# Row-tiled first attention: maxima begun two head pairs ahead, a third buffer of exponentials, scores built from key differences

## The chip, the cores and the metric

The kernel is one program that all eight cores of a Trainium2 chip run at once. Each core has a tensor engine (PE, with its weight loads shown as PEld), a vector engine (DVE), a scalar engine (ACT), GpSimd (POOL) and a queue engine (SP) that issues the DMAs. The metric is the device time of the slowest core in microseconds. Each core computes the first attention and everything behind it on its own; nothing is exchanged.

## The reference

Four batches of 1024 tokens with 128 features pass four layers, each `x = x + layernorm(layer(layernorm(x)))`. The first layer is the long one: causal attention with 16 heads of 64 features and rotary embedding.

```python
q, k, v = x @ wq.T, x @ wk.T, x @ wv.T          # 4 x 1024 x (16 heads * 64)
q, k = rotary(q), rotary(k)
scores = q @ k.T / 8, causal mask
out = softmax(scores) @ v @ wo.T
```

Behind it come a gated feed-forward layer, a second attention over 256-token rows with 16 heads of 8 features, and a mixture-of-experts layer. Inputs and outputs are fp32.

## The kernel before, in words

The first attention runs over 32 **pairs** of heads (`PAIRS` = 8 a batch, `ALL` = 32). A pair's two heads lie on partitions 0 to 63 and 64 to 127, and their products go to the two halves of PE's rows at once: matmuls come in twos, one for each head. A pair passes these stages:

- `project` (L435) gives queries and keys in four products (two halves `c` of 512 tokens each), into the two banks of the PSUM tile `ms`. DVE's `turn` applies the rotary table in twelve operations: four multiplications out of PSUM (`extra<-ms,area`), four shuffles, four additions. The results are `qs` and `ks`.
- Queries and keys are split into a high part (fp32r, ACT `high_part`, `QH`, `KH`) and a low part (DVE `query_low_parts`, POOL `key_low_parts`), so that three fast products stand for one exact one.
- The softmax needs each query's maximum ahead of the scores. `max_visit` (L456) computes approximate scores with one product, queries on the partitions, in nine **visits** (`VISITS`) of up to 512 keys and two heads, each with one or two query tiles, into `ms`. DVE reduces each visit (L1355, `mx<-ms`) and frees `ms` by it. `maxima` (L472) transposes the results, ACT negates them (`mrows`), and two DMAs spread them into a row of `MR`.
- `scores` (L491) computes one **unit** (key tile `kt`, query half `c`; 12 units a pair) in the PSUM tile `st`: three products and a fourth, `ones_row` times `MR`, that subtracts the maxima; then mask products on the diagonal (L494, L497). ACT takes the exponential (L935) into one of two buffers `p0`.
- `weigh` (L513) multiplies by the values into `av`, for each unit. POOL's `add_keys` (L1128, L1129, L1135) adds the exponentials of the key tiles up; `sum_keys` (L527) sums that over the partitions at the pair's end, DVE inverts the sums, two DMAs through memory spread them, and `scale_out` multiplies the output.

Each engine runs its own list in order, and the order is written out by hand. `pair(g)` on PE has eight steps `kt`: in a step, PE computes the scores of key tile `kt + 1`, visits for pair `g + 1` as `VISITS_IN_STEP` says (all nine in steps 1 to 5), and weighs tile `kt`. Values of the next pair follow in step 4, its maxima in step 5 and the projections of pair `g + 2` in steps 5 to 7. PSUM is full: `st` has four banks, `av` two, `ms` two. `take` and `take_pair` make PE wait until the last reader of a bank of `ms` is through. `exponentials` waits until the buffer that it overwrites has been weighed and added up. Two pairs in each batch but the first also carry `project_out` (L540), the output product of the batch before, and one pair in the batches but the last the tokens of the next.

## Time and profile before

| | before |
|---|---|
| median of 3 runs | 1877.56 us (1875.61 to 1880.27) |
| profiled execution, its own time | 1882.89 us |
| its span, slowest core (0) | 1881.1 us |
| PE, DVE, ACT, POOL busy | 81%, 57%, 34%, 40% of the span |
| first attention, pairs | about 50 to 1411 us of the span |

The span is the time from a core's first to its last instruction. Busy shares are averages over stages: the first attention takes three quarters of the span. A busy PE is not PE at its peak, since matmuls are pipelined and their ends are modelled. Where rows merge several instructions, the start is the first one's, and the time is that of the whole row.

### The profile page before, as it was taken

What the parts mean: (1) busy time and instruction counts of PE and PEld (TensorE: products, weight loads), DVE (VectorE), ACT (ScalarE), POOL (GpSimd) and SP (SyncE); (2) the same over time, 40 slices, a digit from 0 to 9 for tenths busy, and PEclk for the clock granted to TensorE, in tenths of its full rate; (3) what the DMA queues carried; (4) which work ended last, traced back from release to release, by engine and by line L of the source; (5) the groups of instructions that cost most, each with busy time, mean ns of one, the idle gap of its engine ahead of it and who ended that gap; (6) DMA issues with size and microseconds to landing.
All of it is one profiled execution on the core that took longest, in us unless ns stands there. A gap on an engine that the chain in (4) does not pass through costs nothing.

```text
span 1881.1 us, 28512 instructions; the slowest of 8 cores (1862.2 to 1881.1 us)
## 1 busy us (share of the span) xinstructions
PE 1524.0 (81%) x11208; PEld 862.3 (46%) x11208; DVE 1080.4 (57%) x1954; ACT 637.6 (34%) x886; POOL 755.7 (40%) x396
## 2 busy tenths in 40 slices
PE   4888888888888888888888888888887867889577
PEld 2444444444554444455444445454445543455245
DVE  5555565566556665555665665556534786755432
ACT  1343333333223433322333333323331223566322
POOL 1445454444444445544454444444561343432000
PEclk7899899999889999999899999889998987899878
DMA  3000000000000000000000000000010300000000
GB/s 93 5 17 20 17 17 17 18 24 22 17 6 23 22 20 17 17 17 17 17 17 18 21 24 20 14 17 18 16 36 12 125 1 1 1 1 2 1 1 6
DMA packets 19972, 36.41 MB, mean 19 GB/s; under 512 B 3904, under 2 KB 13824, under 8 KB 19456
## 3 DMA queue, kind: packets, MB, share of 16 engines
q1 hardware_dynamic: 19840, 34.59, 6.4%
q8 instruction: 90, 1.47, 0.3%
q14 instruction: 42, 0.34, 0.1%
HBM read 33.50 MB, written 0.52 MB: 18 GB/s over the span
## 4 chain that ended last, share of the span: by engine, by line
PE 48%; DVE 25%; POOL 11%; issue 8%; ACT 6%; DMA 1%; DVEq 0%; ACTq 0%; POOLq 0%
DVE mx L1355 13%; PE st L491 9%; PE ms L435 8%; POOL area L1129 7%; PE ms L456 6%; PE av L513 4%; PE ms L443 3%; PE ms L540 3%; ACT area L935 3%; DVE area L1277 2%; DVE area L1252 2%; PE ms L720 2%; PE st L829 2%; DVE extra L1325 2%; POOL rstd L1114 2%
## 5 line engine op out<-in xcount | busy, mean ns | idle before, releaser
L1355 DVE TENSOR_REDUCE mx<-ms 128x2 f32<-128x1024 f32 (+1 forms) x376 | 351.7, 956 | 444.3 <-PE ms L464 245.0
L1135 POOL TENSOR_TENSOR area<-area 128x1536 f32<-128x1536 f32 (+2 forms) x192 | 402.2, 2095 | 380.6 <-ACT area L935 371.0
L935 ACT ACTIVATE area<-st 128x1024 f32<-128x1024 f32 (+3 forms) x384 | 305.5, 808 | 661.9 <-PE st L497 403.9
L491 PE MATMUL st<-parts 64*128 64x512 f32 (+3 forms) x2304 | 314.3, 376 | 70.5 <-ACT area L935 68.8
L513 PE MATMUL av<-area 128*64 128x512 f32 (+3 forms) x1536 | 322.5, 529 | 0.4 <-ACT area L935 0.4
L491 PEld LDWEIGHTS st<-parts 64*128 64x128 f32 x2304 | 187.2, 190 | 205.2 <-issue 106.1
L456 PE MATMUL ms<-parts 64*128 64x512 f32 (+1 forms) x752 | 160.6, 431 | 101.3 <-DVE mx L1355 73.1
L1252 DVE TENSOR_TENSOR extra<-ms,area 128x1024 f32<-128x1024 f32 x128 | 155.1, 1221 | 85.1 <-PE ms L435 84.6
L1114 POOL TENSOR_TENSOR rstd<-var,neghalf 128x8 f32<-128x8 f32 (+3 forms) x34 | 49.7, 1463 | 380.2 <-DVE var L1269 380.1
L435 PE MATMUL ms<-xT,w 128*128 128x512 f32 x256 | 176.0, 803 | 2.4 <-ACT xT L886 1.7
L456 PEld LDWEIGHTS ms<-parts 64*128 64x128 f32 x752 | 82.8, 195 | 204.3 <-DVE mx L1355 157.9
L491 PE MATMUL st<-parts,ones_row 64*128 64x512 f32 (+3 forms) x768 | 138.5, 350 | 0.0
L513 PEld LDWEIGHTS av<-area 128*64 128x64 f32 x1536 | 89.2, 142 | 103.2 <-issue 83.8
L1129 POOL TENSOR_TENSOR area<-area 128x1792 f32<-128x1792 f32 x32 | 127.6, 3989 | 0.0
L1128 POOL COPY area<-area 128x256 f32<-128x256 f32 x32 | 20.5, 641 | 240.8 <-ACT area L935 240.8
L886 ACT ACTIVATE area<-ms 128x512 f32<-128x512 f32 (+1 forms) x100 | 59.4, 595 | 163.7 <-PE ms L443 103.3
L1542 DVE TENSOR_REDUCE mx<-ms 128x1 f32<-128x512 f32 x128 | 85.4, 688 | 34.7 <-PE ms L720 33.9
L1325 DVE STREAM_SHUFFLE extra<-extra 128x512 f32<-128x512 f32 x128 | 88.4, 740 | 0.0
L1120 POOL TENSOR_TENSOR parts<-area,parts 128x1024 fp32r<-128x1024 f32 x32 | 75.9, 2371 | 17.5 <-ACT parts L886 17.5
L1252 DVE TENSOR_TENSOR area<-extra 128x512 f32<-128x512 f32 x128 | 81.8, 682 | 0.0
L443 PEld LDWEIGHTS ms<-w,xT 128*128 128x128 f32 x512 | 60.2, 193 | 46.8 <-issue 46.7
L443 PE MATMUL ms<-w,xT 128*128 128x128 f32 x512 | 65.6, 282 | 19.5 <-DVE mx L1355 17.0
(170 smaller groups left out, 2009.4 us busy)
## 6 DMA issues: line engine op xcount, KB each, us to landing
area<-inverse SPq DMA_DIRECT2D x64, 256.0 KB, 3.9
area<-wmoe SPq DMA_DIRECT2D x8, 514.0 KB, 12.2
w<-wl SPq DMA_DIRECT2D x32, 128.0 KB, 2.1
w<-wl SPq DMA_DIRECT2D x32, 64.0 KB, 1.8
sum_rows<-area SPq DMA_DIRECT2D x128, 2.0 KB
area<-late SPq DMA_DIRECT2D x1, 1622.5 KB, 8.5
x_all<-x_in SPq DMA_DIRECT2D x1, 1536.0 KB, 14.8
area<-rope SPq DMA_DIRECT2D x1, 1024.0 KB, 10.8
```

The source lines that it names most:

```text
L435: nc.tensor.matmul(take(j % 2), w0[:, kind, :], xT[:, batch_of(g) % 2, c * CH:(c + 1) * CH], start=True, stop=True).then_inc(full_dve, 1)
L443: mm = nc.tensor.matmul(to[:, i * P:(i + 1) * P], xT[:, batch_of(g) % 2, (4 * k + i) * P:(4 * k + i + 1) * P], w0[:, 2, :], start=True, st ...
L456: last[h] = nc.tensor.matmul(to[:, h, off:off + width], QH[u][r, i * P:(i + 1) * P], KH[u][r, c * CH:c * CH + width], start=True, stop=True)
L491: last[h] = nc.tensor.matmul(st_pair[c][:, h, a - c * CH:CH], k[r], q[r, a:z], start=(n == 0), stop=(n == 3))
L513: mm = nc.tensor.matmul(av[h * C0:(h + 1) * C0, a:z], v0[:, g % 2, kt, h * C0:(h + 1) * C0], p0[:, kt % 2, h, a:z], start=(kt == 0), stop= ...
L935: nc.scalar.activation(p0[:, kt % 2, :, a:z], st_pair[c][:, :, a - c * CH:CH], ACT.Exp, scale=SCALE0).then_inc(exps, 1)
L1114: nc.gpsimd.tensor_tensor(rstd[:, 0:n], var[:, 0:n], neghalf[:].broadcast_to([P, n]), ALU.pow).then_inc(rstd_ready, 1)
L1129: done = nc.gpsimd.tensor_tensor(psum_keys[:, :, P:T], p0[:, 0, :, P:T], p0[:, 1, :, P:T], ALU.add)
L1135: done = nc.gpsimd.tensor_tensor(psum_keys[:, :, cols], psum_keys[:, :, cols], p0[:, kt % 2, :, cols], ALU.add)
L1252: return nc.vector.tensor_tensor(dst, a, b, op)
L1325: nc.vector.stream_shuffle(turned[:, j % 2, 1], turned[:, j % 2, 1], SWAP).then_inc(dve_own, own.up())
L1355: last = nc.vector.tensor_reduce(columns[:, c, :, k], source[:, :, off:off + width], AX.X, ALU.max)
```

## The change

- **Maxima**: five of the nine visits (`EARLY_VISITS`) are computed for pair `g + 2`, in steps 4 to 6, and four for pair `g + 1`, in steps 0 to 3. Visits 0, 1 and 3 (`ON_SCORES`) go to `st`'s banks of half 0, which hold no scores from key tile 4 on.
- **Exponentials**: `SPARE` = 3 buffers, so that a tile's exponential waits for the tile three before it.
- **Key differences**: the scores of a key tile are left in `st`, and the next tile's products add the difference of its keys to those 128 before. `dk` is that difference (POOL `key_differences`), `DH` and `DL` its high and low parts (ACT `high_differences`, POOL `key_low_parts`). The maxima are subtracted by `ones_row` for tile 0 only. `dk` lies in the place of `qs`.
- **Order**: half 1 comes ahead of half 0; `sum_keys` of a pair stands in step 0 of the next; projections of pair `g + 2`'s keys stand in steps 0 and 1, those of pair `g + 3`'s queries at the end of step 7; `scale_out` is one pair behind in place of two; DVE's `turn` is spread among the visits; the SP list is reordered to match. Before the first pair, PE now also computes five visits of pair 1 and two projections of pair 2.

```diff
-UNITS = [(kt, c) for kt in range(TILES) for c in range(kt // 4, CHUNKS)]
+UNITS = [(kt, c) for kt in range(TILES) for c in ((1, 0) if kt < 4 else (1,))]
...
-VISITS_IN_STEP = {1: (0, 0, 1), 2: (1, 0, 1), 3: (1, 0, 1), 4: (1, 0, 1), 5: (1, 0, 1)}
-TURN_MAXIMA, VALUES_AT = 5, 4
+EARLY_VISITS = 5
+VISITS_BEFORE = {4: (0,), 5: (1,), 6: (3,)}
+VISITS_BEHIND = {0: (5,), 1: (6,), 2: (7,), 3: (8,), 5: (2,), 6: (4,)}
+ON_SCORES = (0, 1, 3)
+VALUES_AT, TURN_MAXIMA, TURN_X = 4, 4, 2
 TURN_ORDER = [(0, 0), (0, 1), (1, 0), (1, 1), (2, 0), (2, 1), (0, 2), (0, 3), (1, 2), (1, 3), (2, 2), (2, 3)]
-PROJECT_IN_STEP = {5: (0, 2), 6: (2, 3), 7: (3, 4)}
-HIGH_AFTER = {(0, 1): 0, (1, 0): 1}
-HIGH_PARTS = 2
+KEYS_IN_STEP = {0: 2, 1: 3}
+SPARE = 3
...
-        QH, QL, KH, KL, MR = ([parts[:, 2 * n + u, :] for u in range(2)] for n in range(5))
+        QH, QL = ([ops0[:, 3 * n + u, :] for u in range(3)] for n in range(2))
+        KH, DH, DL = ([ops0[:, 6 + 2 * n + u, :] for u in range(2)] for n in range(3))
+        MR = ops0[:, 12, :]
...
+        p0 = [p_area[:, 0], p_area[:, 1], p_more[:, 0]]
...
+        dk = qs
...
+            sp.wait_ge(rope_done, 2 * CHUNKS)
+            load_wqk0(1)
+            sp.wait_ge(values_ready, 2)
+            load_wv0(1)
+            max_rows(0)
+            sp.wait_ge(rope_done, 2 * 2 * CHUNKS)
+            load_wqk0(2)
+            for g in range(ALL):
                 if g > 0:
                     sums_to_rows(g - 1)
+                if g + 3 < ALL:
+                    sp.wait_ge(rope_done, 2 * CHUNKS * (g + 3))
+                    load_wqk0(g + 3)
+                if g > 0:
+                    spread_inverses(g - 1)
                 if g + 2 < ALL:
-                    sp.wait_ge(rope_done, 2 * CHUNKS * (g + 2))
-                    load_wqk0(g + 2)
                     sp.wait_ge(values_ready, 2 * (g + 2))
                     load_wv0(g + 2)
                 if g + 1 < ALL:
                     max_rows(g + 1)
-                if g > 0:
-                    spread_inverses(g - 1)
...
+                if n in ON_SCORES:
+                    before = [m for m in ON_SCORES if m < n]
+                    if before:
+                        pe.wait_ge(max_free, visits_before(g, before[-1]) + 1)
+                    elif g > 1:
+                        pe.wait_ge(exps, PER_PAIR * (g - 2) + unit(3, 0) + 1)
+                    else:
+                        pe.wait_ge(first_free, len(VISITS))
+                    return st_pair[0]
+                for k in range(2):
+                    take(k, by=(max_free, visits_before(g, n) + 1))
+                return ms_pair
...
+                if kt == 0 and c == 0 and g + 1 < ALL:
+                    pe.wait_ge(max_free, visits_before(g + 1, ON_SCORES[-1]) + 1)
+                high, low = DH[g % 2][:, cols], DL[g % 2][:, cols]
+                products = [(high, QH[u]), (high, QL[u]), (low, QH[u])]
+                if kt == 0:
+                    products.append((ones_row[:, g % 2], MR))
                 for n, (k, q) in enumerate(products):
-                    if kt == 0 and c == 0 and n == 3:
+                    if kt == 0 and c == 1 and n == 3:
                         pe.wait_ge(rows0_loaded, 2 * DMAS * (g + 1))
                     for h, r in enumerate(head_rows):
-                        last[h] = nc.tensor.matmul(st_pair[c][:, h, a - c * CH:CH], k[r], q[r, a:z], start=(n == 0), stop=(n == 3))
+                        last[h] = nc.tensor.matmul(st_pair[c][:, h, a - c * CH:CH], k[r], q[r, a:z],
+                                                   start=(kt == 0 and n == 0), stop=(n == len(products) - 1),
+                                                   skip_group_check=True)
...
-                coming, further, visit = g + 1 < ALL, g + 2 < ALL, 0
                 for kt in range(TILES):
-                    for place, number in enumerate(VISITS_IN_STEP.get(kt, (0, 0, 0)) if coming else (0, 0, 0)):
-                        for _ in range(number):
-                            max_visit(g + 1, visit)
-                            visit += 1
-                        if place < 2:
-                            if kt + 1 < TILES and (kt + 1, place) in UNITS:
-                                scores(g, kt + 1, place)
-                            elif kt + 1 == TILES and coming:
-                                scores(g + 1, 0, place)
+                    if kt == TILES - 1 and g + 1 < ALL:
+                        for c in (1, 0):
+                            scores(g + 1, 0, c)
+                    visits(g + 2, VISITS_BEFORE.get(kt, ()))
+                    if kt + 1 < TILES:
+                        for c in ((1, 0) if kt + 1 < 4 else (1,)):
+                            scores(g, kt + 1, c)
+                    for n in VISITS_BEHIND.get(kt, ()):
+                        visits(g + (1 if n >= EARLY_VISITS else 2), (n,))
+                    if kt == VALUES_AT and g + 1 < ALL:
+                        values(g + 1)
                     for c in range(kt // 4, CHUNKS):
                         weigh(g, kt, c)
-                    if kt == VALUES_AT and coming:
-                        values(g + 1)
-                    if kt == TURN_MAXIMA and coming:
+                    if kt == 0 and g > 0:
+                        sum_keys(g - 1)
+                    if kt in KEYS_IN_STEP and g + 2 < ALL:
+                        project(g + 2, KEYS_IN_STEP[kt])
+                    if kt == TURN_X and g % PAIRS == PAIRS - 3 and batch_of(g) + 1 < B:
+                        transposed_x(batch_of(g) + 1)
+                    if kt == TURN_MAXIMA and g + 1 < ALL:
                         maxima(g + 1)
-                    if kt == TURN_MAXIMA and g % PAIRS == PAIRS - 3 and batch_of(g) + 1 < B:
-                        transposed_x(batch_of(g) + 1)
-                    if further:
-                        for j in range(*PROJECT_IN_STEP.get(kt, (0, 0))):
-                            project(g + 2, j)
-                sum_keys(g)
+                if g + 3 < ALL:
+                    for j in range(CHUNKS):
+                        project(g + 3, j)
...
+            visits(1, range(EARLY_VISITS))
+            for j in range(CHUNKS):
+                project(2, j)
             pe.wait_ge(ops_prepared, 1)
-            for c in range(CHUNKS):
+            for c in (1, 0):
...
+            def high_differences(g):
+                act.wait_ge(dk_done, g + 1)
+                copy(DH[g % 2], dk).then_inc(dhi_done, 1)
...
-                gone, tile = divmod(TILES * g + kt - 2, TILES)
+                gone, tile = divmod(TILES * g + kt - SPARE, TILES)
...
+                    if (kt, c) == (1, 0) and g > 0:
                         drain_sums(g - 1)
-                    if coming and (kt, c) in HIGH_AFTER:
-                        high_part(g + 1, HIGH_AFTER[kt, c])
-                    if (kt, c) == (VALUES_AT + 1, 1) and coming:
+                    if (kt, c) == (1, 0) and g + 2 < ALL:
+                        high_part(g + 2, 0)
+                    if (kt, c) == (3, 0) and g % PAIRS == PAIRS - 3 and batch_of(g) + 1 < B:
+                        drain_x(batch_of(g) + 1)
+                    if (kt, c) == (3, 0) and g + 2 < ALL:
+                        high_part(g + 2, 1)
+                    if (kt, c) == (4, 1):
+                        drain_av(g, 0)
+                    if (kt, c) == (VALUES_AT + 1, 1) and g + 1 < ALL:
                         values(g + 1)
-                    if (kt, c) == (TURN_MAXIMA + 1, 1) and coming:
                         minus_maxima(g + 1)
-                    if (kt, c) == (TURN_MAXIMA + 1, 1) and g % PAIRS == PAIRS - 3 and batch_of(g) + 1 < B:
-                        drain_x(batch_of(g) + 1)
-                drain_av(g, 0)
+                    if (kt, c) == (7, 1) and g + 2 < ALL:
+                        high_differences(g + 2)
...
+            def key_differences(g):
+                pool.wait_ge(qlo_done, g + 1)
+                pool.wait_ge(rope_done, 2 * CHUNKS * (g + 1))
+                nc.gpsimd.tensor_copy(dk[:, 0:P], ks[:, 0:P])
+                nc.gpsimd.tensor_tensor(dk[:, P:T], ks[:, P:T], ks[:, 0:T - P], ALU.subtract).then_inc(dk_done, 1)
             def key_low_parts(g):
-                u = g % 2
-                pool.wait_ge(hi_done, HIGH_PARTS * (g + 1))
-                nc.gpsimd.tensor_tensor(KL[u], ks, KH[u].bitcast(F32), ALU.subtract).then_inc(klo_done, 1)
+                pool.wait_ge(dk_done, g + 1)
+                pool.wait_ge(dhi_done, g + 1)
+                nc.gpsimd.tensor_tensor(DL[g % 2], dk, DH[g % 2].bitcast(F32), ALU.subtract).then_inc(klo_done, 1)
...
+                    if kt == 6 and g + 2 < ALL:
+                        key_differences(g + 2)
                     add_keys(g, kt)
+                if g + 2 < ALL:
+                    key_low_parts(g + 2)
...
+                    if g > 0 and j == 0:
+                        dve.wait_ge(klo_done, g)
+                    if g > 0 and j == CHUNKS:
+                        dve.wait_ge(hi_done, 2 * g)
+                        dve.wait_ge(dk_done, g)
...
+                turn(g + 2, (1, 0), (2, 0))
                 if half_out:
                     attention_out(g % PAIRS - 2)
                 if next_tokens:
                     moments(TILES, lambda i: x_all[:, (batch_of(g) + 1) * TILES + i, :])
-                if g >= 2:
-                    scale_out(g - 2)
-                if g + 1 < ALL:
-                    query_low_parts(g + 1)
-                    maxima(g + 1)
+                visits(g + 1, 5)
+                turn(g + 2, (1, 1), (2, 1), (0, 2), (1, 2), (2, 2))
+                visits(g + 1, 6)
+                turn(g + 2, (0, 3), (1, 3), (2, 3))
+                visits(g + 1, 7)
                 if g > 0:
                     invert_sums(g - 1)
+                visits(g + 1, 8)
+                visits(g + 2, 0)
+                if g + 2 < ALL:
+                    query_low_parts(g + 2)
+                visits(g + 2, 1, 2, 3, 4)
+                if g > 0:
+                    scale_out(g - 1)
+                turn(g + 3, (0, 0), (0, 1))
                 if half_out:
                     add_attention(batch_of(g) - 1, g % PAIRS - 2)
                 if next_tokens:
                     batch_tokens(batch_of(g) + 1, known=True)
-                if g + 2 < ALL:
-                    turn(g + 2)
-            scale_out(ALL - 2)
```

On PE the visits of a pair stood alternately with the other work, each on `ms` (`L456`, pair `g + 1`); `L491` are scores, `L513` is the weighing. Before, from step 2 on:

```order
L491 MATMUL st<-parts 128x512 [waits exps]
L491 MATMUL st<-parts 128x512 x5
L491 MATMUL st<-parts,ones_row 128x512 x2
L456 MATMUL ms<-parts 128x512 [waits max_free]
L456 MATMUL ms<-parts 128x512
L513 MATMUL av<-area 64x256 [waits exps]
L513 MATMUL av<-area 64x256
L513 MATMUL av<-area 64x512 [waits exps]
L513 MATMUL av<-area 64x512
L456 MATMUL ms<-parts 128x512 [waits max_free]
L456 MATMUL ms<-parts 128x512
```

After, the whole of step 5, where visit 1 goes to `st` and visit 2 to `ms` (`L495` is the visit, `L536` are scores, `L560` is the weighing):

```order
L495 MATMUL st<-ops 128x512 [waits max_free]
L495 MATMUL st<-ops 128x512
L500 MATMUL st<-mask_ops 128x128 x2
L503 MATMUL st<-mask_ops 128x64 x2
L536 MATMUL st<-ops 128x256 [waits exps]
L536 MATMUL st<-ops 128x256 x5
L541 MATMUL st<-mask_ops 128x64 x2
L544 MATMUL st<-mask_ops 128x128 x2
L495 MATMUL ms<-ops 128x512 [waits values_ready,rows_ready]
L495 MATMUL ms<-ops 128x512
L560 MATMUL av<-p_more,area 64x384 [waits exps]
L560 MATMUL av<-p_more,area 64x384
```

The product with `ones_row` is gone there, and the two visits wait for the readers of different tiles.

DVE before, at a pair's boundary: the last additions of `turn`, then `scale_out` (`area<-area`), the queries' low parts, and all the reductions in a row.

```order
L1252 TENSOR_TENSOR area<-extra 128x512 [waits dve_own] x2
L1252 TENSOR_TENSOR area<-area 128x1024 [waits av_free,inv_loaded]
L1252 TENSOR_TENSOR parts<-area,parts 128x1024 [waits rope_done,hi_done]
L1355 TENSOR_REDUCE mx<-ms 128x2 [waits max_full1,max_full0,rows_ready]
L1355 TENSOR_REDUCE mx<-ms 128x2 [waits max_full1,max_full0] x6
L1355 TENSOR_REDUCE mx<-ms 128x2
```

DVE after, at the same place: `scale_out` stands ahead of `turn`, and the reduction of visit 5 among its operations (`L1439`).

```order
L1334 TENSOR_TENSOR area<-area 128x1024 [waits av_free,inv_loaded]
L1334 TENSOR_TENSOR extra<-ms,area 128x1024 [waits rope_done,full_dve] x2
L1402 STREAM_SHUFFLE extra<-extra 128x512 [waits bank0_free]
L1334 TENSOR_TENSOR area<-extra 128x512 [waits dve_own,klo_done]
L1439 TENSOR_REDUCE mxs<-ms 128x2 [waits max_full1,max_full0]
L1402 STREAM_SHUFFLE extra<-extra 128x512 [waits bank1_free]
L1334 TENSOR_TENSOR area<-extra 128x512 [waits dve_own]
L1334 TENSOR_TENSOR extra<-ms,area 128x1024 [waits rope_done,full_dve]
L1402 STREAM_SHUFFLE extra<-extra 128x512 [waits bank0_free]
L1334 TENSOR_TENSOR area<-extra 128x512 [waits dve_own,dk_done,hi_done]
```

The reductions no longer form one block; the additions wait for POOL's low parts and differences of the pair before.

## Rows read from the trace of the kernel before

**Rows 1.** The page's chain that ended last, shares of the span by line.

```profile
DVE mx L1355 13%; PE st L491 9%; PE ms L435 8%; POOL area L1129 7%; PE ms L456 6%; PE av L513 4%; PE ms L443 3%; PE ms L540 3%; ACT area L935 3%; DVE area L1277 2%; DVE area L1252 2%; PE ms L720 2%; PE st L829 2%; DVE extra L1325 2%; POOL rstd L1114 2%
```

**Rows 2.** Windows: length; busy PE, PEld, DVE, ACT, POOL; PE clock; DMA share, GB/s.

```profile
743.30:784.20 40.90, 34.39 (x267) 18.21 (x267) 24.33 (x33) 14.39 (x20) 19.29 (x10) 0.96 0.08 20
44.00:85.00 41.00, 34.58 (x237) 17.97 (x237) 22.07 (x29) 12.42 (x16) 18.44 (x8) 0.87 0.02 6
...
820.00:822.00 2.00, 2.00 (x20) 2.00 (x19) 1.07 (x2) 0.00 (x0) 0.00 (x0) 1.00 0.05 11
...
769.30:771.30 2.00, 2.00 (x3) 0.66 (x2) 0.34 (x1) 0.00 (x0) 0.00 (x0) 0.50 0.05 14
```

**Rows 3.** Timeline, POOL and ACT: start us, us, instruction [idle before, releaser].

```profile
743.32 0.46 POOL L1128 COPY area<-area 128x256 f32<-128x256 f32 x1 [9.79 <-ACT area L935]
...
784.17 0.46 POOL L1128 COPY area<-area 128x256 f32<-128x256 f32 x1 [9.79 <-ACT area L935]
...
747.86 1.91 ACT L935 ACTIVATE area<-st 128x512 f32<-128x512 f32 x3 [4.60 <-POOL area L1129]
```

**Rows 4.** Timeline of PE: that pair, and L435 of the next.

```profile
748.51 0.55 PE L491 MATMUL st<-parts 64*128 64x128 f32 x6 [1.57 <-ACT area L935]
...
754.34 0.49 PE L456 MATMUL ms<-parts 64*128 64x512 f32 x2 [0.45 <-DVE mx L1355]
...
768.73 3.65 PE L435 MATMUL ms<-xT,w 128*128 128x512 f32 x4
...
773.59 1.12 PE L435 MATMUL ms<-xT,w 128*128 128x512 f32 x2
774.64 0.97 PE L491 MATMUL st<-parts 64*128 64x512 f32 x6
775.45 0.40 PE L491 MATMUL st<-parts,ones_row 64*128 64x512 f32 x2
775.69 0.20 PE L494 MATMUL st<-mask_ops 64*128 64x64 bf16 x2
...
781.25 1.94 PE L513 MATMUL av<-area 128*64 128x512 f32 x8
783.12 0.62 PE L491 MATMUL st<-parts 64*128 64x256 f32 x6
...
809.41 1.96 PE L435 MATMUL ms<-xT,w 128*128 128x512 f32 x4
```

**Rows 5.** Waits of PE for DVE in that pair: total us, times, longest.

```profile
PE ms L456 <- DVE mx L1355: 2.2, 4, 0.9
...
PE ms L472 <- DVE mx L1252: 1.0, 1, 1.0
...
PE ms L443 <- DVE mx L1355: 0.5, 1, 0.5
```

**Rows 6.** Groups by form: count | busy us, mean ns | idle before, releasers.

```profile
L1355 DVE TENSOR_REDUCE mx<-ms 128x2 f32<-128x1024 f32 x188 | 230.4, 1226 | 254.9 <-PE ms L456 199.4 <-PE ms L464 55.6
...
L1120 POOL TENSOR_TENSOR parts<-area,parts 128x1024 fp32r<-128x1024 f32 x32 | 75.9, 2371 | 17.5 <-ACT parts L886 17.5
...
L886 ACT ACTIVATE parts<-area 128x1024 fp32r<-128x1024 f32 x64 | 67.4, 1053 | 23.4 <-DVE area L1252 23.4
```

**Rows 7.** Timeline: PE's first scores, and DVE at the end of `turn(1)`.

```profile
50.35 0.97 PE L491 MATMUL st<-parts 64*128 64x512 f32 x6
...
56.57 1.23 DVE L1252 TENSOR_TENSOR parts<-area,parts 128x1024 fp32r<-128x1024 f32 x1
```

**Rows 8.** Timeline: reciprocal of the sums, then the loads that spread it.

```profile
768.23 0.94 DVE L1369 RECIPROCAL inv_rows<-sum_rows 16x128 f32<-16x128 f32 x1
...
772.54 1.15 SPq L343 DMA_DIRECT2D area<-inverse  x2
```

**Rows 9.** DMA issues: count, KB each, median us to landing.

```profile
area<-inverse SPq DMA_DIRECT2D x64, 256.0 KB, 3.9
```

**Rows 10.** Waits of DVE, 44 to 1408 us: total us, times, longest.

```profile
DVE area L1252 <- DMA area<-inverse: 14.6, 2, 7.6
```

174 lines of the change are left out of this document (93 added, 81 removed).

## The prediction, made before the changed kernel was run

> **What bounds the kernel now.** I read the chain of waits first. Its longest member is DVE's reduction of the visits, followed by PE's scores and projections and by POOL's first sum of exponentials [rows 1]. So no single engine is the bound: the chain passes from one to the other. Next I took one steady pair out of the timeline. It lasts from one POOL copy (743.32) to the next (784.17), 40.85 us [rows 3]. In it PE is busy 34.39 us, DVE 24.33, POOL 19.29 and ACT 14.39 [rows 2]. PE is thus what a pair can be shortened to, and 6.5 us of the pair are PE's gaps.
>
> The gaps have two sources. One is `ms`: a visit fills both banks, PE's next waits until DVE has reduced them (one reduction 1226 ns [rows 6]), and PE stands for 0.45 us ahead of one such visit [rows 4]; visits, values and transposed maxima together wait 3.7 us a pair for DVE [rows 5]. The other is the two buffers of exponentials: ACT stands 4.60 us until POOL's first sum is through [rows 3], and PE's scores behind it 1.57 us [rows 4].
>
> A third loss is inside PE's busy time. After the thin stretch of visits, the granted clock is 0.50 (1.2 of 2.4 GHz) from 769.3 to 771.3 [rows 2]; two projections take 3.65 us there and 1.96 us a pair later, where the clock stays up [rows 4]. That is 1.69 us.
>
> **The change, part by part.**
>
> *The product that subtracts the maxima* stays for key tile 0 only. Two matmuls, one for each head, run side by side: from their start at 775.45 to the next instruction at 775.69 it is 0.24 us for 512 columns [rows 4]. The ten units of tiles 1 to 7 have 3584 columns, so 7 x 0.24 = 1.68 us a pair leave PE. The lower bound is nothing, if weight loads come to set the pace of the three products left; the upper is their 0.40 us of busy time each [rows 4], 2.8. I take 1.68, the distance between starts.
>
> *Key differences* add to POOL one subtraction of 896 and one copy of 128 columns, together about one 1024-wide subtraction of 2371 ns, and to ACT one copy of 1053 ns [rows 6]. POOL comes to 21.7 us and ACT to 15.4 us a pair, both far under PE; this costs nothing while PE has 31 us of work. If the cover went, it would be 3.4 us in a chain. The new accumulating products have the form of the old ones, and I price them alike.
>
> *Visits spread over seven steps.* DVE keeps its work. Five visits a pair now stand in steps 4 to 6 and alternate between `st` and `ms`, so that PE can compute one while DVE reduces the other. What is left I worked out by setting the four lists of a pair side by side. Step lengths come from start-to-start distances: 0.81 us for a 512-wide unit without the product, 1.05 for a projection, 1.87 for weighing two 512-wide halves [rows 4], and for the rest the same distances scaled by width. From PE's scores of tile 0 (step 7) as zero, steps 0 to 6 then start at about 4.7, 10.9, 16.0, 19.5, 22.4, 26.6 and 28.6 us, and the pair ends near 31. DVE, in its new order, reduces visit 5 from 7.4 to 8.6, while PE weighs until 8.6: a wait of 0.1 to 0.3 us for `sum_keys`. The same holds for the key projection of step 1 (visit 6 reduced at 14.8, PE there at 14.75), for visit 7 (0.1), visit 3 and visit 4 (0.2 and 0.4). Together that is about 0.8 us. ACT's exponentials end 0.4 to 2 us ahead of the scores that need them in every step.
>
> *Three buffers.* The exponential of tile 3 now waits for POOL's first sum, and not that of tile 2. POOL starts that sum at about 10.7 (after `sum_keys`, which has moved into step 0) and ends at 15.2; ACT reaches tile 3 at 17.1. The stall of 4.60 us goes, and PE's 1.57 with it. Next late behind it is PE itself. The wait now queued on POOL ahead of the sums (`sums_ready`) holds back only the sums of that pair, since the exponentials of tiles 5 to 7 wait for sums that are 5 us older.
>
> *Moved waits on SP.* The load of the next query weights waits for the end of `turn` and stands ahead of the store of the inverses; at 18.5 it is released, and the reciprocal comes at 19.8. So nothing is held.
>
> *The clock.* With gaps of at most 0.4 us in place of 1.6, I expect no stretch at the half level, so the 1.69 us come back.
>
> A steady pair then is PE's 34.39 - 1.68 - 1.69 = 31.0, plus 0.8 of waits: **31.8 us**, 9.05 less than 40.85. Thirty-one pairs (all but the last, which POOL's sums pace in either kernel) give 280.6 us.
>
> *The start* is longer. PE's first scores stood at 50.35; `turn(1)` was through at 56.5, just ahead of the query low parts [rows 7]. Now ACT's copy (1.05), the first visit (0.6), five reductions (6.1), about 0.9 of handoffs and two projections (2.1) come between: 67.4, so 17.1 us more. The work is that of a later pair, but the last pairs give it back only in part, and I have counted them as full gains already. The nine pairs with an output product or new tokens carry more DVE work in a shorter pair; I add 1 us for each, between 0 and 3.
>
> The sum against the profiled execution: 1882.9 - 280.6 + 17.1 + 9 = 1628.4. The median of the runs is 0.28% lower than that execution, which gives **1624 us**. Bounds: a pair of 30.5 (no waits, 0.5 from the products) gives 1583; one of 33.5 gives 1676.
>
> **The rivals.**
>
> *DVE becomes the partner that PE waits for.* DVE is busy 24.3 of 31.8 us, 77%, against 60% now, and every operation has a fixed place. If each handoff costs as much as now, 3.7 us a pair stay [rows 5]: a pair of 35.5, and 1882.9 - 31 x 5.35 + 26.1 = 1743, at the median's level 1738. For it: my lists meet within 0.1 us at four places. Against it: two tiles alternate, and the reductions are no longer one block. The Trainium skill (TensorEngine Tiling (Array Packing), Performance Considerations, PSUM Bottleneck) says the same of row-tiled work: it speeds up the tensor engine but not what empties PSUM, which may become the bottleneck. By that rule this rival would be the likelier one; the trace has DVE with 16 us of idle time a pair, so I do not put it first.
>
> *The clock does not stay up.* Denser work on eight cores may be granted less, or thin stretches remain. The worst pair-long window now has 0.87 [rows 2]; at that, 31.0 becomes 35.7 and the pair 36.4, and the time 1766. Against it: in the densest stretch that the kernel has, 820 to 822, with PE busy throughout, the clock is 1.00 [rows 2]. The Trainium skill (TensorE: Matmul & The Clock Gate, Part 1: The HAM clock gate) warns of a current limit that holds a die at 13/16 of the clock when three or more of its cores run dense matmuls. By it I would estimate 38.2 us of PE work a pair and a time near 1840; no window of this trace shows that value as a level of its own.
>
> *Slower: `scale_out` in front of `turn`.* DVE's list now has `scale_out(g - 1)`, which waits for two DMAs, ahead of the multiplications that free `ms` for everything after. From the reciprocal to the landing it is 768.23 to 772.54 + 1.15 + 3.9 = 777.6, 9.4 us [rows 8, 9], and in my lists there are 11.6 us for it. If the loads come late by the longest such wait seen, 7.6 us [rows 10], in every pair, the pair is 39.4; the idle time brings the half clock back, 1.7 more, 41.1. With the longer start the time is 1882.9 + 8 + 26 = 1917, or 1911. It decides from a lateness of some 7 us a pair on. Against it: the long wait occurred twice in 32 pairs.
>
> *The waits only move.* Then a pair stays at 40.3, the start eats the rest, and the time is that of before.
>
> **How the numbers follow.** Forecast 0.62, DVE as partner 0.20, clock 0.09, slower 0.06, moved waits 0.03. The first three are faster by far more than 0.3% (about what a measurement of this kernel tells from no change): faster 0.91, same 0.03, slower 0.06. The forecast's own range is 1583 to 1680; to hold eight in ten I take in most of the second case and some of the third, up to 1750.
>
> **What would show it.** Right: pairs of 31 to 33 us between two of POOL's copies; PE's idle time a pair under 2 us; no ACT idle time put down to POOL's first sum; `ones_row` matmuls at 128 in place of 768; clock 1.00 in a steady pair; first scores near 67 us. Wrong: PE's visits or projections waiting for DVE by more than 3 us a pair (first rival); a clock under 0.95 in a window of a pair (second); DVE waiting for `area<-inverse` in most pairs (third); POOL without idle time, which would mean that its chain of sums, differences and low parts paces the pair, which I put at 26 us.

## The result, and the profile of the changed kernel

The changed kernel is faster: the ratio to the kernel before is **0.8997, with a 95% interval of 0.8979 to 0.9014**. The profiled execution took 1688.93 us against 1882.89 us. The forecast was 1624 us, with a range of 1580 to 1750. The time lies inside the range, and the sum of the forecast was 60 us too low. The median of all timed runs, 1715.59 us (1688.80 to 1769.83), is no measure of the kernel: in two of them the cores of one die had a lower granted clock than the others, so here and below I compare the undisturbed ones alone, which lie at 1689 to 1691 us.

Busy times and instructions of each engine, and then the chain that ended last by line, from the page of the changed kernel:

```profile
PE 1404.9 (83%) x10568; PEld 804.2 (48%) x10568; DVE 1259.9 (75%) x1954; ACT 668.4 (40%) x918; POOL 839.9 (50%) x461
...
DVE mxs L1439 14%; PE av L560 6%; DVE extra L1334 6%; PE st L536 6%; PE ms L474 6%; DVE area L1334 5%; DVE ops L1334 3%; PE ms L587 3%; PE ms L495 3%; DVE area L1359 2%; DVE extra L1402 2%; PE ms L574 2%; PE ms L777 2%; PE st L886 2%; DVE stats L1345 2%
```

Beside [rows 1], POOL's first sum of exponentials has left the row (it stood there with 7%). In its place stand operations of DVE: `extra`, `area` and `ops` of L1334 together have 14%. DVE's busy share rose from 57% to 75%, with the same operations as before. That is the first sign that something was wrong with a step of the forecast.

Next the pairs, from one POOL copy to the next as in [rows 3]. The copies of the changed kernel (the first, and two in the middle):

```profile
80.47 0.40 POOL L1205 COPY area<-area 128x256 f32<-128x256 f32 x1 [12.07 <-ACT area L996]
...
663.69 0.40 POOL L1205 COPY area<-p_more 128x256 f32<-128x256 f32 x1 [7.93 <-ACT area L943]
...
698.41 0.40 POOL L1205 COPY area<-area 128x256 f32<-128x256 f32 x1 [7.94 <-ACT area L943]
```

And the first of before:

```profile
58.50 0.40 POOL L1128 COPY area<-area 128x256 f32<-128x256 f32 x1 [24.79 <-ACT area L935]
```

The stretch from the first copy to the last, before and then changed (columns as in [rows 2]):

```profile
58.50:1392.50 1334.00, 1124.82 (x8601) 618.95 (x8603) 772.26 (x1150) 447.68 (x624) 619.48 (x288) 0.93 0.07 18
...
80.50:1204.20 1123.70, 1003.14 (x7985) 561.09 (x7983) 942.47 (x1140) 475.64 (x654) 697.34 (x348) 0.97 0.08 22
```

A steady pair takes **34.7 us** in place of 40.85; the forecast was 31.8. The 31 distances together shrank from 1334.0 to 1123.7 us, that is by 210.3; PE's busy time in them fell by 121.7 and its idle time by 88.6. The first copy comes 22.0 us later, and what lies behind the last copy is 5.6 us shorter. So the spans differ by 210.3 - 22.0 + 5.6 = 193.9 us, which is the whole difference.

Windows of that pair, and of two short stretches in it:

```profile
653.40:688.10 34.70, 31.40 (x247) 16.77 (x245) 30.54 (x33) 15.29 (x21) 21.80 (x13) 0.95 0.08 23
669.80:671.80 2.00, 1.94 (x4) 0.52 (x6) 0.11 (x2) 0.00 (x0) 2.00 (x1) 0.59 0.00 0
671.80:673.80 2.00, 2.00 (x18) 1.72 (x18) 1.92 (x4) 0.45 (x1) 0.09 (x1) 0.55 0.00 0
```

The columns after the length are PE, PEld, DVE, ACT and POOL. POOL at 21.8 and ACT at 15.3 are what the forecast gave them. PE's own busy time fell by 3.0, and PE stands for 3.3 us a pair where 0.8 was expected. DVE is the surprise: **30.54 us busy where before it was 24.33** [rows 2], in the same number of instructions (33). And the clock fell to 0.59 and 0.55 in two stretches, near the lower of its two levels, where I had expected none.

DVE's groups by form, changed kernel (count | busy us, mean ns | idle before):

```profile
L1334 DVE TENSOR_TENSOR extra<-ms,area 128x1024 f32<-128x1024 f32 x128 | 153.5, 1219 | 100.7 <-PE ms L474 100.6
L1334 DVE TENSOR_TENSOR area<-extra 128x512 f32<-128x512 f32 x128 | 143.0, 1120 | 9.2
L1439 DVE TENSOR_REDUCE mxs<-ms 128x2 f32<-128x1024 f32 x95 | 115.7, 1218 | 13.8 <-PE ms L503 8.3 <-PE ms L495 5.5
L1334 DVE TENSOR_TENSOR area<-area 128x1024 f32<-128x1024 f32 x32 | 91.4, 2857 | 9.0 <-DMA area<-inverse 9.0
L1334 DVE TENSOR_TENSOR ops<-area,ops 128x1024 fp32r<-128x1024 f32 x32 | 64.1, 2003 | 0.0
L1334 DVE TENSOR_TENSOR mxs<-mxs 128x8 f32<-128x8 f32 x40 | 52.8, 1320 | 1.2
```

The four that have changed, in the kernel before:

```profile
L1252 DVE TENSOR_TENSOR area<-extra 128x512 f32<-128x512 f32 x128 | 81.8, 682 | 0.0
L1252 DVE TENSOR_TENSOR area<-area 128x1024 f32<-128x1024 f32 x32 | 39.4, 1232 | 14.8 <-DMA area<-inverse 14.6
L1252 DVE TENSOR_TENSOR parts<-area,parts 128x1024 fp32r<-128x1024 f32 x32 | 39.1, 1222 | 0.3
L1252 DVE TENSOR_TENSOR mx<-mx 128x8 f32<-128x8 f32 x40 | 7.1, 178 | 1.2
```

The rotary additions went from 682 to 1120 ns, `scale_out` from 1232 to 2857, the queries' low parts from 1222 to 2003, and the joining of two tiny tiles of maxima from 178 to 1320. Multiplications, shuffles and reductions kept their durations. A pair has four additions and one of each of the others: 4 x 0.44 + 1.62 + 0.78 + 1.14 = 5.3 us of the 6.2 that DVE gained. What the four have in common is that both of their inputs are tensors in SBUF. The multiplications have one in PSUM, reductions and shuffles have one input.

Where that meets PE is seen in the timeline. POOL, DVE and PE in one pair of the changed kernel:

```profile
653.39 2.37 POOL L1196 TENSOR_TENSOR ops<-area,ops 128x1024 fp32r<-128x1024 f32 x1
653.42 3.42 DVE L1334 TENSOR_TENSOR area<-area 128x1024 f32<-128x1024 f32 x1
...
664.04 4.01 POOL L1206 TENSOR_TENSOR area<-p_more,area 128x1792 f32<-128x1792 f32 x1
666.14 2.47 DVE L1334 TENSOR_TENSOR area<-extra 128x512 f32<-128x512 f32 x1
668.53 1.28 DVE L1439 TENSOR_REDUCE mxs<-ms 128x2 f32<-128x768 f32 x2
669.86 1.79 PE L474 MATMUL ms<-xT,w 128*128 128x512 f32 x2 [2.15 <-DVE mxs L1439]
671.58 2.16 PE L536 MATMUL st<-ops 64*128 64x512 f32 x12
```

POOL's sum runs until 664.04 + 4.01 = 668.05. DVE's addition starts at 666.14 and ends at 668.61, 0.56 us behind it, so it seems to have stood until POOL was through and then to have done its work. `scale_out` at 653.42 ends 1.08 us behind POOL's low parts. Behind the addition stands the reduction of visit 6, which frees `ms`, and for that PE waits 2.15 us with the projection of the next keys. Behind that wait the clock is down. In the pair after this one the same instructions stand behind the same wait, at full speed:

```profile
704.60 1.12 PE L474 MATMUL ms<-xT,w 128*128 128x512 f32 x2 [2.16 <-DVE mxs L1439]
705.65 1.25 PE L536 MATMUL st<-ops 64*128 64x512 f32 x12
```

So the wait is 2.15 us, and the lower clock costs 0.67 + 0.91 = 1.6 us more where it comes. It comes in most pairs, not in all: of the 27 waits of 2.15 to 2.18 us at this place, 8 were followed by full speed. The length of the wait alone doesn't decide it, and what does isn't shown.

PE's waits over the first attention (44 to 1180 us), total, times, longest:

```profile
PE ms L474 <- DVE mxs L1439: 61.6, 30, 2.2
PE ms L574 <- DVE mxs L1439: 18.4, 7, 3.8
PE ms L495 <- DVE extra L1334: 17.5, 24, 2.4
```

The first row is this wait: once a pair, 2.05 us each on the mean.

### The profile page after: what moved, and what is told of

Its sections match the earlier page's. It is cut to its first block, busy times and chain, and to the rows that moved or that the text cites. A ratio compares the mean times of both kernels' runs of the same rounds, so it can differ in the third digit from the quotient of the medians.

```text
span 1687.1 us, 27359 instructions; the slowest of 8 cores (1671.3 to 1687.1 us)
## 1 busy us (share of the span) xinstructions
PE 1404.9 (83%) x10568; PEld 804.2 (48%) x10568; DVE 1259.9 (75%) x1954; ACT 668.4 (40%) x918; POOL 839.9 (50%) x461
## 4 chain that ended last, share of the span: by engine, by line
PE 40%; DVE 40%; issue 13%; POOL 3%; ACT 2%; DMA 1%; DVEq 0%; SPq 0%; POOLq 0%; ACTq 0%
DVE mxs L1439 14%; PE av L560 6%; DVE extra L1334 6%; PE st L536 6%; PE ms L474 6%; DVE area L1334 5%; DVE ops L1334 3%; PE ms L587 3%; PE ms L495 3%; DVE area L1359 2%; DVE extra L1402 2%; PE ms L574 2%; PE ms L777 2%; PE st L886 2%; DVE stats L1345 2%
## 5 line engine op out<-in xcount | busy, mean ns | idle before, releaser
L996 ACT ACTIVATE area<-st 128x1024 f32<-128x1024 f32 (+3 forms) x256 | 201.0, 812 | 328.9 <-PE st L536 227.8
L1212 POOL TENSOR_TENSOR area<-area 128x1280 f32<-128x1280 f32 (+2 forms) x128 | 274.4, 2144 | 57.5 <-ACT area L996 50.1
L536 PE MATMUL st<-ops 64*128 64x512 f32 (+3 forms) x2304 | 291.4, 373 | 1.6 <-ACT p_more L996 1.2
L1439 DVE TENSOR_REDUCE mxs<-ms 128x2 f32<-128x1024 f32 (+3 forms) x283 | 236.5, 863 | 48.9 <-PE ms L503 43.1
L536 PEld LDWEIGHTS st<-ops 64*128 64x128 f32 x2304 | 203.8, 197 | 144.9 <-issue 109.8
L1334 DVE TENSOR_TENSOR extra<-ms,area 128x1024 f32<-128x1024 f32 x128 | 153.5, 1219 | 100.7 <-PE ms L474 100.6
L560 PE MATMUL av<-area 128*64 128x512 f32 (+3 forms) x1024 | 205.7, 509 | 1.8 <-ACT area L996 1.8
L474 PE MATMUL ms<-xT,w 128*128 128x512 f32 x256 | 150.9, 697 | 64.0 <-DVE mxs L1439 61.6
L1212 POOL TENSOR_TENSOR area<-area,p_more 128x1536 f32<-128x1536 f32 (+2 forms) x64 | 137.3, 2145 | 34.2 <-ACT p_more L996 30.9
L495 PE MATMUL ms<-ops 64*128 64x512 f32 (+1 forms) x566 | 116.8, 424 | 39.8 <-DVE extra L1334 17.5
L1334 DVE TENSOR_TENSOR area<-extra 128x512 f32<-128x512 f32 x128 | 143.0, 1120 | 9.2
L1439 DVE TENSOR_REDUCE mxs<-st 128x2 f32<-128x1024 f32 (+2 forms) x101 | 120.5, 1197 | 2.1 <-PE st L503 1.2
L1633 DVE TENSOR_REDUCE mxs<-ms 128x1 f32<-128x512 f32 x128 | 85.5, 689 | 34.6 <-PE ms L777 33.9
L1334 DVE TENSOR_TENSOR area<-area 128x1024 f32<-128x1024 f32 (+3 forms) x53 | 99.4, 1884 | 9.5 <-DMA area<-inverse 9.0
L560 PE MATMUL av<-p_more,area 128*64 128x512 f32 (+3 forms) x512 | 101.4, 503 | 0.0
```

The lines of the kernel that those rows point to most:

```text
L474: nc.tensor.matmul(take(j % 2), w0[:, kind, :], xT[:, batch_of(g) % 2, c * CH:(c + 1) * CH], start=True, stop=True).then_inc(full_dve, 1)
L495: last[h] = nc.tensor.matmul(to[:, h, off:off + width], QH[u][r, i * P:(i + 1) * P], KH[g % 2][r, c * CH:c * CH + width], start=True, stop ...
L536: last[h] = nc.tensor.matmul(st_pair[c][:, h, a - c * CH:CH], k[r], q[r, a:z], start=(kt == 0 and n == 0), stop=(n == len(products) - 1), ...
L560: mm = nc.tensor.matmul(av[h * C0:(h + 1) * C0, a:z], v0[:, g % 2, kt, h * C0:(h + 1) * C0], p0[(TILES * g + kt) % SPARE][:, h, a:z], star ...
L996: nc.scalar.activation(p0[(TILES * g + kt) % SPARE][:, :, a:z], st_pair[c][:, :, a - c * CH:CH], ACT.Exp, scale=SCALE0).then_inc(exps, 1)
L1212: done = nc.gpsimd.tensor_tensor(psum_keys[:, :, cols], psum_keys[:, :, cols], this[:, :, cols], ALU.add)
```

## The experiments

Two questions stood. Does POOL's work lengthen DVE's operations, and does one place then cost the 2.9 us a pair that the forecast lacks? And which part of the change brought the 194 us? All ratios are to the kernel before, timed beside them on the same chip. Where no interval stands, the time is that of one run; the others are medians.

| kernel | what | us | ratio (95%) |
|---|---|---|---|
| after | | 1688.9 | 0.8997 (0.8979 to 0.9014) |
| e1 | after, POOL's sums cut to 16 columns | 1604.7 | |
| e2 | after, reduction of visit 6 earlier | 1643.1 | **0.8739 (0.8716 to 0.8762)** |
| e3 | after, `scale_out` later | 1691.3 | 0.8989 (0.8974 to 0.9003) |
| e4 | e2 and e3 | 1672.9 | 0.8889 (0.8866 to 0.8911) |
| e5 | after, four products for every key tile | 1704.8 | |
| e6 | after with two buffers | 1695.3 | 0.9035 (0.9009 to 0.9062) |
| e7 | before without the product of the maxima in tiles 1 to 7 | 1884.8 | 1.0031 (1.0018 to 1.0045) |
| e8 | before with three buffers | 1772.7 | |
| e9 | before with three idle additions of POOL a pair | 1988.8 | 1.0589 (1.0568 to 1.0610) |
| e10 | after, all visits on `ms` | 1878.2 | 1.0002 (0.9987 to 1.0016) |
| e11 | e2, `scale_out` behind addition (2,1) | 1646.8 | 0.8764 (0.8750 to 0.8779) |
| e13 | e2, four products for every key tile | 1665.7 | 0.8869 (0.8844 to 0.8894) |

### e1: POOL's sums cut short

```diff
-                    nc.gpsimd.tensor_copy(psum_keys[:, :, 0:P], before[:, :, 0:P]).then_inc(pool_own, own.up())
-                    done = nc.gpsimd.tensor_tensor(psum_keys[:, :, P:T], before[:, :, P:T], this[:, :, P:T], ALU.add)
+                    nc.gpsimd.tensor_copy(psum_keys[:, :, 0:16], before[:, :, 0:16]).then_inc(pool_own, own.up())
+                    done = nc.gpsimd.tensor_tensor(psum_keys[:, :, P:P + 16], before[:, :, P:P + 16], this[:, :, P:P + 16], ALU.add)
...
-                    cols = slice(kt * P, T)
+                    cols = slice(kt * P, kt * P + 16)
```

> The changed kernel with POOL's sums of exponentials cut to 16 columns of each key tile (the rest of the sums is left out, so the softmax is not scaled rightly). Key differences and low parts stay on POOL. Theory A: an operation of DVE that reads two tensors in SBUF stands until the POOL operation under way has ended. Then the additions of the turn go back from 1120 to about 690 ns, scale_out from 2857 to about 1230 (unless it meets the low parts, 2.4 us), the queries' low parts from 2003 to 1222, the joining of the maxima from 1320 to 180; the pair goes from 34.7 to 31.5 to 32.5 us and the time to 1590 to 1620. Theory B: these operations are long because of their own place among DVE's waits, not because of POOL: durations stay within 15%, the pair at 34 or more, the time above 1665.

1604.73 us in its one run. DVE's forms and PE's wait at the projection:

```profile
L1335 DVE TENSOR_TENSOR area<-extra 128x512 f32<-128x512 f32 x128 | 88.2, 692 | 9.2
L1335 DVE TENSOR_TENSOR area<-area 128x1024 f32<-128x1024 f32 x32 | 85.3, 2664 | 10.2 <-DMA area<-inverse 10.2
L1335 DVE TENSOR_TENSOR ops<-area,ops 128x1024 fp32r<-128x1024 f32 x32 | 38.9, 1216 | 0.0
L1335 DVE TENSOR_TENSOR mxs<-mxs 128x8 f32<-128x8 f32 x40 | 7.1, 179 | 1.2
...
PE ms L474 <- DVE mxs L1440: 12.3, 31, 1.5
```

Not a line of DVE's program was changed, and the additions are back at 692 ns, the low parts at 1216, the joining at 179. `scale_out` alone stays at 2664: it starts beside POOL's low parts of the keys, which e1 leaves as they are. So POOL's operations are what lengthens them. The wait at the projection falls from 61.6 to 12.3 us.

### e9: idle work on POOL in the kernel before

The cross-check, in a kernel that never showed the effect: three additions in memory that nothing else touches, behind each pair's last sum.

```diff
+                for _ in range(3):
+                    pool.wait_ge(pool_own, own.seen())
+                    nc.gpsimd.tensor_tensor(idle[:, 1], idle[:, 0], idle[:, 2], ALU.add).then_inc(pool_own, own.up())
```

> The kernel before with three additions of 1024 columns (2.4 us each) put on POOL at the end of each pair, where it had nothing to do for 9.8 us; they touch memory that no other engine uses. Theory A (an operation of DVE that reads two SBUF tensors stands until the POOL operation under way has ended): the additions of the turn, which ran while POOL was idle, go from 682 to 1200 to 1900 ns on the mean, shuffles and reductions stay within 3%, and the pair lengthens by 1 to 3 us although POOL has no dependence on anybody: 1905 to 1975. Theory B (DVE's lengthening came from its own order): no duration moves by more than 5%, time within 0.5% of before.

1988.82 us, **5.9% slower**, from 7.9 us a pair of work whose result no engine uses. That is more than the 1905 to 1975 expected; the additions' mean lies inside what was expected. Timeline, the group by form, and PE's wait:

```profile
778.50 7.92 POOL L1170 TENSOR_TENSOR idle<-idle 128x1024 f32<-128x1024 f32 x3
778.86 5.33 DVE L1260 TENSOR_TENSOR area<-extra 128x512 f32<-128x512 f32 x2
...
791.00 0.46 POOL L1132 COPY area<-area 128x256 f32<-128x256 f32 x1 [4.58 <-ACT area L939]
...
L1260 DVE TENSOR_TENSOR area<-extra 128x512 f32<-128x512 f32 x128 | 195.2, 1565 | 0.0
...
PE ms L531 <- DVE extra L1260: 89.2, 30, 3.0
```

The two last additions of `turn`, 1.28 us together in the kernel before, take 5.33 beside it. PE's sums over the keys (L531) then wait 3.0 us for the multiplications behind them. POOL's own sums aren't late by the idle work: ahead of its next copy POOL still stands idle for 4.58 us. Nor is it the other place of the operands in memory, which e9 shares with e8: there the additions took 682 ns. This is the strongest evidence, since the idle additions share no data with anything. It also says how the kernel before escaped: in [rows 3] POOL is idle for 9.79 us ahead of its copy, and in such a gap, ahead of the copy at 743.32, its additions stood, at their full speed:

```profile
733.98 1.28 DVE L1252 TENSOR_TENSOR area<-extra 128x512 f32<-128x512 f32 x2
```

The Trainium skill (SBUF — State Buffer, Who interferes with whom) says that a DVE instruction with two SBUF inputs contends with a GpSimd instruction that reads SBUF, since its second input comes through a read interface that the two share. The same page of the Trainium skill (Summary: rules for kernel authors) says that the second of the two to issue is blocked until the first has finished. The runs agree: 682 to 1565 ns in e9, with reductions (1226) and shuffles (736) as they were.

### e2: the one place

```diff
-                turn(g + 2, (1, 1), (2, 1), (0, 2), (1, 2), (2, 2))
+                turn(g + 2, (1, 1), (2, 1), (0, 2), (1, 2))
                 visits(g + 1, 6)
-                turn(g + 2, (0, 3), (1, 3), (2, 3))
+                turn(g + 2, (2, 2), (0, 3), (1, 3), (2, 3))
```

> The changed kernel with one edit on DVE: the reduction of visit 6 stands ahead of the addition (2, 2) of the turn. Theory A: that addition (2.47 us, begun 2 us before POOL's first sum ended) holds the reduction, and with it PE's projection of step 1 for 2.15 us, after which PE has the half clock. With the edit PE's wait there falls under 1 us, the half clock goes, and the pair becomes 32.5 to 33.5 us; the time 1620 to 1655. Rival: DVE's total, 30.5 of 34.7 us, sets the pair whatever the order; then it moves by less than 0.5 us a pair and the time stays above 1670.

1643.1 us, 46 us or 2.7% below the changed kernel (2.9% by the two ratios), by moving one reduction ahead of one addition. DVE, PE and a window of a pair:

```profile
672.09 1.29 DVE L1439 TENSOR_REDUCE mxs<-ms 128x2 f32<-128x768 f32 x2 [0.18 <-PE ms L503]
673.29 1.22 DVE L1334 TENSOR_TENSOR area<-extra 128x512 f32<-128x512 f32 x1
...
673.54 1.13 PE L474 MATMUL ms<-xT,w 128*128 128x512 f32 x2
...
649.80:681.70 31.90, 30.18 (x249) 16.32 (x247) 30.21 (x33) 15.42 (x21) 22.12 (x12) 1.00 0.09 25
```

The reduction no longer stands behind an addition that POOL holds up, the projection starts without a wait, and the clock is 1.00 over the pair. DVE is as busy as before the swap (30.21): the collisions are still there, only not where PE waits. A pair is 31.9 us. From the first copy to the last:

```profile
78.70:1160.10 1081.40, 989.13 (x7985) 553.27 (x7983) 937.11 (x1140) 476.88 (x654) 706.73 (x348) 0.99 0.08 22
```

The 31 distances sum to 1081.4 us, 252.6 less than before and 42.3 less than in the changed kernel. Of the 42.3, PE's idle time is 28.3 and its busy time, for the same matmuls at a higher clock, 14.0. e1, without most collisions, lies another 38 us lower; how much of that is collisions and how much the shortened sums was not parted.

### e3, e4 and e11: the longest operation is not the one that costs

`scale_out` had grown most, to 2857 ns. e3 puts it behind the two multiplications:

```diff
+                turn(g + 3, (0, 0), (0, 1))
                 if g > 0:
                     scale_out(g - 1)
-                turn(g + 3, (0, 0), (0, 1))
```

> The changed kernel with scale_out placed behind the two multiplications of the next turn in place of ahead of them. In the changed kernel it begins with POOL's low parts and takes 3.42 us for 1.2. Theory A: behind the multiplications it meets an idle POOL and takes 1.2 us; PE's visit 5, which waited 0.82 us, comes that much earlier: 0.6 to 0.9 us a pair, 1660 to 1672. Rival: the later waits of the pair absorb it, 1683 to 1690.

1691.25 us, no gain. Yet it did for the operation what it was meant to do. DVE's group, PE at the projection in a steady pair, and PE's wait of the first attention:

```profile
L1334 DVE TENSOR_TENSOR area<-area 128x1024 f32<-128x1024 f32 x32 | 42.7, 1334 | 9.2 <-DMA area<-inverse 9.2
...
664.61 1.13 PE L474 MATMUL ms<-xT,w 128*128 128x512 f32 x2 [2.15 <-DVE mxs L1439]
...
PE ms L574 <- DVE mxs L1439: 45.0, 22, 4.9
```

1.5 us a pair left DVE, and a steady pair did become shorter, 33.9 us in place of 34.7: PE waits less ahead of visit 5 (6.0 us in all in place of 17.5), and behind the 2.15 us at the projection the clock stays up in 15 of 25 pairs, where it did in 8 of 27. But `scale_out` now stands between the multiplications and the reduction of visit 5, and `sum_keys` (L574) waits for that reduction, 45.0 us in place of 18.4. The 31 distances come to 1123.0 us against 1123.7. So the collision wasn't free; the move cost as much in another place as it gave. I had expected a gain from it, and the rival, by which later waits take it up, was right but for 1 us.

e4 is both edits together.

> Both edits of DVE's order at once. Theory A: the gains add, 2 to 3 us a pair: 1595 to 1640, the best so far. Rival (DVE's total sets the pair): no better than 1660.

1672.9 us, 30 us *worse* than e2 alone. The waits of `sum_keys` are those of e3, 45.0 us (22 of them), against 18.4 (7) in e2. Other waits became shorter: from first copy to last, PE stands 12 us more than in e2, and its busy time for the same matmuls is 15 us longer, at a mean clock of 0.97 in place of 0.99. A second miss.

e11 leaves the multiplications first, and puts `scale_out` of pair `g - 2` farther back, where POOL is idle, on top of e2:

```diff
-                turn(g + 2, (1, 1), (2, 1), (0, 2), (1, 2))
+                turn(g + 2, (1, 1), (2, 1))
+                if g > 1:
+                    scale_out(g - 2)
+                turn(g + 2, (0, 2), (1, 2))
                 visits(g + 1, 6)
```

> The changed kernel with the reduction of visit 6 ahead of the addition (2, 2) and scale_out behind the addition (2, 1), where DVE waited 0.9 us for PE and POOL is idle. Against the swap alone (pair 31.9 us) PE's 0.83 us ahead of visit 5 go and scale_out takes 1.2 us in place of 3.4: pair 31.0 to 31.5, time 1612 to 1632. Rival: scale_out there meets the start of POOL's sums and delays both, so the time stays at 1638 to 1650.

1646.84 us, no better than e2. `scale_out` took 1239 ns there, and PE's waits ahead of visit 5 fell from 21.5 to 12.6 us, but the additions took 1256 ns in place of 1185; where the rest was lost wasn't traced. So neither place for `scale_out` brought time, and moving visit 6's reduction did. It isn't shown that the collisions left in e2 cost nothing.

### e5 and e13: what PE's work is worth

A fourth product (low parts of both, so of the form of the one removed) for key tiles 1 to 7, on the changed kernel and on e2:

```diff
                 if kt == 0:
                     products.append((ones_row[:, g % 2], MR))
+                else:
+                    products.append((low, QL[u]))
```

> The changed kernel with a fourth product again for key tiles 1 to 7 (low part of the key differences times low part of the queries, the size of the product that the change dropped). It tells what the dropped product is worth now. If PE sets the pair, it costs the 1.68 us that were put down for it: 31 x 1.68 = 52, so 1735 to 1745. If DVE sets it, PE's wait of 2.15 us in step 1 takes part of it up: 0.8 to 1.3 us a pair, 1712 to 1730.

> The swap of e2 with the fourth product of e5. In the changed kernel that product cost 0.5 us a pair, since PE was waiting for DVE. With the swap PE is busy nearly throughout, so if PE now sets the pair the product costs its full 1.4 to 1.8 us: 1685 to 1702 against 1642. If DVE still sets the pair: under 0.8 us, below 1668.

e5: 1704.76 us, 16 us more, or 0.5 us a pair, less than either expectation had it. e13: 1665.73 us, 23 us more than e2, or 0.7 us a pair, as the second case had it. The work by the forecast is 1.68 us a pair. In neither kernel does all of it reach the time, so PE alone is the bound in neither. In e13, without the wait at the projection, the share is larger, but it is still a value at which DVE's order has a part in the pair. How much of the 1.68 is only a wrong price of the product, and how much is hidden, these two runs can't part.

### e7 and e8: parts of the change alone

e7 takes the product with `ones_row` out of the kernel before, for tiles 1 to 7 (its scores there lack the maxima).

```diff
+                if kt > 0:
+                    products = products[:3]
```

> The kernel before with the product of ones_row left out for key tiles 1 to 7 (the maxima are not subtracted there, so the result is not the reference's). It shows this part of the change alone. PE work falls by 1.68 us a pair. If all of it lay on the path: 1878 - 52 = 1826. PE waits for DVE and ACT in that kernel, so I expect 0.6 to 1.4 us a pair, 1835 to 1860; no change (above 1872) if the visits' exchange with DVE sets the pair.

1884.8 us, 0.3% *slower*. The work taken away from PE gave nothing, which was the rival. PE's waits over the span rose, for the exponentials from 68.8 to 93.4 us and for the reductions of the visits from 73.1 to 89.9, and the granted clock of the cores came out lower, at 0.895 to 0.902 against 0.916 to 0.929. Where PE waits for ACT and DVE, less work of its own only makes longer waits, and here the clock fell as well.

e8 gives the kernel before the third buffer; for that the operands move to another place in memory, and nothing else changes.

```diff
-        p0 = cut(4096, 4 * T).rearrange("p (b h t) -> p b h t", b=2, h=2)
+        p_area = cut(4096, 4 * T).rearrange("p (b h t) -> p b h t", b=2, h=2)
+        p0 = [p_area[:, 0], p_area[:, 1], p_more]
...
-                gone, tile = divmod(TILES * g + kt - 2, TILES)
+                gone, tile = divmod(TILES * g + kt - 3, TILES)
```

> The kernel before with three buffers of exponentials and nothing else changed. ACT's 4.60 us behind POOL's first sum go, PE's 1.57 us and what follows. If the visits behind it come earlier too, 1.5 to 2.5 us a pair: 1800 to 1835. Rival: the visits' exchange with DVE sets steps 1 to 5, and PE merely waits longer for DVE there: less than 0.4 us a pair, 1865 to 1880.

1772.73 us in one run: **105 us less, more than half of what the whole change brought**, and more than the 1800 to 1835 expected, from 1024 columns more of memory for each head. The window of one pair (37.1 us), and PE's projections in it:

```profile
684.70:721.80 37.10, 32.32 (x267) 17.64 (x267) 24.23 (x33) 14.52 (x21) 19.27 (x10) 1.00 0.08 22
...
708.04 1.96 PE L440 MATMUL ms<-xT,w 128*128 128x512 f32 x4
```

In the kernel before, the four projections took 3.65 us at the half clock [rows 4]; here they take 1.96, and PE's busy time for the same 267 matmuls falls from 34.39 to 32.32. So the buffer gave back 1.7 us of waits and 2.1 us of clock. The waits for the reductions stayed (71.7 us over the span, none longer than 1.1).

### e6 and e10: one part of the change undone

e6 sets `SPARE = 2` in the changed kernel.

> The changed kernel with two buffers of exponentials in place of three. As the prediction had it, ACT's stall behind POOL's first sum comes back and with it 1.6 us of PE a pair: 1730 to 1745. Rival: in the new order ACT reaches tile 2 only 1 us after POOL begins, the stall is 3 us long but PE has projections and weighing to do in it; tiles 5 and 7 then wait for sums that stand behind the key differences, together 0.3 to 1 us a pair: 1697 to 1720.

1695.26 us, only 6 us more, and the intervals of the two ratios overlap. ACT's stall is back (ACT's waits for POOL's first sum, total, times, longest):

```profile
ACT area L996 <- POOL area L1206: 115.5, 31, 4.6
```

That is 3.7 us in each pair, and PE hardly notices it: from 44 to 1190 us its scores wait for those exponentials by 3.0 us in all. The buffer that is worth 105 us in the old order is worth 6 at most in the new one.

e10 puts all nine visits on `ms`:

```diff
-ON_SCORES = (0, 1, 3)
+ON_SCORES = ()
```

> The changed kernel with all nine visits on ms, none on the banks of the scores. The early visits then exchange ms with DVE one by one again. DVE reduces them from 680.4 to 688 in a row already, with the queries' low parts between, so PE would wait before visits 1 to 4 and, behind the values and the maxima, longer: 1.5 to 4 us a pair, 1730 to 1810. Rival: DVE is the bound in that stretch anyway and PE only changes where it waits: under 0.5 us, 1685 to 1705.

1878.2 us: **the whole gain is gone**. PE at the values, its waits over the span, and the stretch from first copy to last:

```profile
662.22 3.52 PE L482 MATMUL ms<-w,xT 128*128 128x128 f32 x16 [1.98 <-DVE mxs L1437]
...
PE ms L495 <- DVE mxs L1437: 91.3, 121, 1.5
...
PE ms L482 <- DVE mxs L1437: 50.7, 30, 2.0
...
82.90:1392.50 1309.60, 1065.63 (x7985) 594.82 (x7983) 937.87 (x1140) 475.88 (x654) 694.97 (x347) 0.93 0.07 18
```

The visits wait for DVE's reductions, 91.3 us in place of some 9, and the values 50.7 where the changed kernel has no such wait. In the pair shown the values then take 3.52 us at the lower clock, where the changed kernel has 2.05 at 679.65. Against the changed kernel PE's idle time over the 31 distances grew by 123 us, and its busy time for the same number of matmuls by 62, at a mean clock of 0.93 in place of 0.97. So the clock adds half as much again to the waits. I had expected 1730 to 1810.

Beside e8 this says more. With three buffers the kernel before needs 1773 us, and the changed kernel without those banks 1878. The rest of the change, without the banks, thus loses what the buffer gives, and it pays only together with them.

The parts don't add up. The third buffer is 105 us alone and 6 in company, and the dropped product is nothing alone and, by adding its like, 16 in company. The banks are 189 in company; alone, in the old order, they weren't tried. The key differences and the moved `sum_keys` and projections had no run of their own.

## Why the prediction was right in its sign and 60 us off in its size

Step by step, against its profiled sum of 1628.4 us and 1688.93 measured:

- **The step that failed: "DVE keeps its work", with reductions and additions at the durations of before.** DVE's busy time a pair went from 24.33 to 30.54, since the change moved its operations with two SBUF inputs into POOL's sums (e1, e9). Durations belong to the operation and to what runs beside it, and I had taken them as belonging to the operation.
- **Visits spread, waits of 0.8 us a pair.** Measured 3.3. The largest is one that I had named: visit 6 "reduced at 14.8, PE there at 14.75". The addition ahead of it took 2.47 us where I had 0.69, and 2.15 us of wait came of it. e2 removes it.
- **The clock, 1.69 us back.** Wrong in the changed kernel, where the wait at the projection is in most pairs followed by stretches such as those at 0.59 and 0.55, which cost 1.6 us. Right in the pairs shown of e2 and e8, with 1.00.
- **A pair of 31.8 us.** Measured 34.7, and 31.9 in e2. That the last agrees is partly luck: PE's busy time there is 30.2 in place of 31.0, and its waits 1.7 in place of 0.8.
- **The dropped product, 1.68 us a pair.** Measured by adding its like: 0.5 (e5), 0.7 (e13), and nothing where the old order stood (e7). PE's busy time a pair at the full clock is 32.32 in e8 and 30.18 in e2, 2.1 less and inside the bounds; the share that I gave it in the time was too high.
- **Key differences cost nothing.** In a pair POOL and ACT got the work that was forecast, and PE waits for none of it. But the cover that I had named was PE's, and POOL's low parts are what `scale_out` stands behind (e1). What that collision costs is open, since moving it gave and took as much (e3).
- **Three buffers, 1.57 us and ACT's stall.** The stall is gone. As a cause of the gaps before, it was undersized: alone it brings 3.8 us a pair (e8), since it also takes the half clock away.
- **The start, 17.1 us more.** Measured 22.0 at POOL's first copy, and PE's first scores stood at 74.24, where I had 67.4. I began my sum behind `turn(1)` and left out what the key differences of pair 0 do ahead of it. The transposed maxima of pair 0 come at 48.69, against 44.10 before; on every one of the eight cores they come later, by 2.2 to 5.3 us. ACT now copies the differences ahead of the values:

```profile
34.79 1.06 ACT L943 ACTIVATE ops<-area 128x1024 fp32r<-128x1024 f32 x1 [2.46 <-POOL area L1190]
```

It waits 2.46 us for POOL and takes 1.06, and PE's first visit stands behind the values. That is 3.5 of the 4.6 us, and it is the chain of 3.4 us that the prediction had named for the case that the cover goes.

- **Nine special pairs, 1 us less gain each.** The nine longest distances, three around each output product, gained 7.2 us each, in e2 7.8; the forecast was 8.05. The other 22, those with the next batch's tokens among them, gained 6.6 each, in e2 8.3, against 9.05.

In sum: 280.6 - 9 = 271.6 us were forecast for the 31 distances and 210.3 came, 61.3 us fewer, against the 60.5 that the sum missed; start and end nearly cancel (+4.9, -5.6). e2 brings 252.6, so the collision ahead of visit 6's reduction is 42 of the 61.3 us. Of the 19 left in e2, most lies in the first distance (4 us less gain than 9.05) and in six around the pairs that prepare the next batch's tokens, those that begin with pairs 3 to 5, 12, 20 and 21 (15 us together); they are 34.8 to 37.8 us long. There DVE and PE have work that my steady pair lacks; which of it costs how much wasn't traced.

**The rivals.** DVE as the partner that PE waits for was the nearest: PE waits over 3 us a pair, as its sign said, though at its price the pair would have been 35.5. I had argued it from handoffs, and its real cause was none of the things that I had weighed. I put it at 0.20 and against it DVE's 16 us of idle time, an argument from durations that the change itself made false. The clock was not a cause of its own: it fell behind waits, behind 19 of the 27 at the projection. `scale_out`'s DMA waits came to 9.0 us in all, fewer than before; its own length, which I had not questioned, more than doubled.

## What to carry to other kernels

Before a DVE operation with two SBUF inputs is moved, look at what POOL does at its new place: its price there can reach the remaining time of POOL's instruction plus its own, and the instruction behind it in DVE's list is late by as much. Look not for the operation that grew most but for the one behind which the other engine's release stands, and look at what stands behind its new place too; moving the 2.9 us one gained nothing (e3), and moving a reduction ahead of a 2.5 us one gained 46 us. A wait of PE can be paid twice, as the clock may fall behind it: in e10, 62 us came to 123 us of waits. And a part of a change can be worth nothing, or less, without another (e8, e10).

## What the runs showed of the hardware

- An addition of 128x512 out of SBUF took 682 ns beside an idle POOL, 1120 in the changed kernel, and 1565 with unrelated additions of POOL beside it; one of 128x8 took 178 and 1320. Multiplications with an input in PSUM (1219), reductions (1218) and shuffles (733) didn't change. POOL pays too: its 1024-wide idle additions took 2574 ns in place of about 2370.
- A wait of PE of 2.15 us for DVE was followed by stretches with a granted clock of 0.59 and 0.55, and what followed cost 1.6 us more (e10: 1.98 us of wait, then 3.52 in place of 2.05). But 8 of 27 such waits in the changed kernel and 15 of 25 in e3 were followed by full speed, so the length of the wait alone didn't decide it. In e4, behind a wait of 1.25 us, `sum_keys` took 1.06, as in the changed kernel without a wait (1.07).
- Dense work was granted the full clock: 1.00 over whole pairs in e2 and e8, on a core of eight that all ran the same; from 600 to 640 us of e2 it was 1.00 on all eight.
